# Tables of three on-chip sorts of graph edges: from one row of 832 chunks to eight columns over 128 partitions

**Trace summary.** The page is one execution under the profiler, slowest core; times in us unless marked ns, Lnnn a source line. Parts: engine busy times, 40 slices in busy tenths (PEclk is TensorE's granted clock), DMA queues, the critical chain, the costliest instruction groups (busy, mean ns, idle before and its releaser), DMA issues. The chain is left out here.

```text
span 7915.0 us, 120335 instructions
## 1 busy us (share of the span) xinstructions
PE 5430.0 (69%) x23622; PEld 3980.9 (50%) x23625; DVE 5308.3 (67%) x12633; ACT 2715.6 (34%) x10214; POOL 4371.6 (55%) x7065
## 2 busy tenths in 40 slices
PE   6265666634767676866666666799577777777798
PEld 4133333322444444335555555688455555555687
DVE  8677666676766675546666665774577777777666
ACT  1022222221322222224444444211455555565211
POOL 0377777726777776466666666100466666666311
PEclk8576676666777777877777777999788888888899
DMA  3132333323333333343343333355355555555411
GB/s 109 54 88 81 87 87 87 86 76 105 106 108 107 116 106 91 120 129 113 112 116 110 105 118 108 113 160 162 98 143 143 144 143 140 146 143 140 90 43 38
DMA packets 449612, 865.34 MB, mean 109 GB/s; under 512 B 78488, under 2 KB 284424, under 8 KB 448906
## 3 DMA queue, kind: packets, MB, share of 16 engines
q0 software_dynamic: 194048, 574.45, 26.3%
q1 hardware_dynamic: 238442, 251.25, 10.2%
q10 hardware_dynamic: 16416, 31.99, 1.2%
HBM read 718.55 MB, written 298.46 MB: 128 GB/s over the span
## 5 line engine op out<-in xcount | busy, mean ns | idle before, releaser
L860 PE MATMUL ps<-ring 128*128 x3528 | 1489.4, 547 | 1000.5 <-issue 304.9
L860 PEld LDWEIGHTS ps<-ring 128*128 128x128 f32 x3528 | 727.2, 252 | 1494.2 <-issue 1458.0
L1557 PE MATMUL ps<-big,ring 128*128 128x128 f32 x4928 | 959.8, 355 | 573.6 <-issue 246.6
L834 ACT CAST ring<-ohb 128x128 f32<-128x128 bf16 x1764 | 523.8, 298 | 2044.8 <-DVE ohb L797 1254.8
L1557 PEld LDWEIGHTS ps<-big,ring 128*128 128x128 f32 x4928 | 842.6, 253 | 682.0 <-issue 424.1
L761 POOL DMA_INDIRECT ring<-xl_d,idx x832 | 846.2, 1017 | 611.2 <-DVEq L580 263.5
L1481 POOL DMA_INDIRECT big<-x_d,idx x832 | 805.1, 968 | 572.8 <-ACT ring L1509 425.4
L1773 POOL DMA_INDIRECT ring<-kv_d,gidx x754 | 723.0, 959 | 609.0 <-issue 492.3
L761 POOL DMA_INDIRECT ring<-x_d,idx x832 | 835.3, 1004 | 314.2 <-issue 126.8
L797 DVE TENSOR_SCALAR ohb<-iotab,keyf,nbase 128x128 bf16<-128x128 bf16 x1764 | 588.8, 334 | 463.6 <-remote 174.0
L807 DVE TENSOR_TENSOR big<-big,ps 128x257 f32 (+1 forms) x1764 | 755.0, 428 | 209.8 <-issue 154.9
(11 more groups left out here) (428 smaller groups left out, 9885.8 us busy)
## 6 DMA issues: line engine op xcount, KB each, us to landing
bas_d<-big SPq DMA_DIRECT2D x1232, 128.0 KB
att_d<-wreg SPq DMA_DIRECT2D x464, 132.0 KB
big<-bas_d SPq DMA_DIRECT2D x49, 1024.0 KB, 5.6
x_d<-ring SPq DMA_DIRECT2D x147, 128.0 KB, 1.7
gh_d<-aside ACTq DMA_DIRECT2D x49, 384.0 KB
ring<-xl_d,idx POOLq DMA_INDIRECT x832
ring<-x_d,idx POOLq DMA_INDIRECT x832
big<-x_d,idx POOLq DMA_INDIRECT x832
```

The source lines that it names most:

```text
L834: S.copy(ohf[:, q % G1, :], ohb[:, q % G1, :]).then_inc(e["ohf"], 1)
L860: T.matmul(ps[k][:, 0:D], ohf[:, k, :], rows[:, slot, :].rearrange("p a d -> p (a d)"), start=True, stop=True)
L1557: last = nc.tensor.matmul(ps[c % BANKS2][:, 0:FW].rearrange("p (n h b) -> p n h b", n=NB, h=H)[:, :, h, :], xs[:, j, h * P:(h + 1) * P], w ...
```

**Timings so far.**

- median of three runs: 7899.04 us
- the profiled execution: 7916.77 us, span 7915.0 us
- TensorE busy, mean granted clock: 5430.0 us (69%), 0.803
- VectorE busy: 5308.3 us (67%)
- GpSimd busy: 4371.6 us (55%)
- ScalarE busy: 2715.6 us (34%)

**Task.**

```python
agg = segment_sum(x[src], dst); out = agg / deg @ W_l.T + b_l + x @ W_r.T           # layer 0
red = segment_sum(h[src] + relvectors[rel], dst); h = gru(red, h)                   # layer 1
out = relu(segment_sum(xw[src, rel_type] * norm, dst))                              # layer 2
e = exp(scores - m[src]); att = segment_sum(e / denom[src] * v[dst], src)           # layer 3
x = layernorm(x + layer(x))                                                         # after each
```

**Change tried.** The first and the last window of each chunk are read straight from the sorted words, as a column of eight per partition (`col_w`), with two elements of every 128. For `by_dst` and `by_rel` the first window of the next partition comes by one matmul with a shifted identity, the running sum goes over eight elements in each partition and then over the partitions by one matmul with an upper triangle. `by_src` uses the columns as they are. The comparison runs over eight columns of 128 chunks in place of seven. The row of the pieces' ends is no longer written by VectorE: a DMA on SyncE's queue sends it from the columns (104 partitions of eight). GpSimd's early gathers in layer 0 wait for `indexed`, which follows `idx`, and its 25th chunk also waits for that DMA.

```diff
 def sort_tables_dve:
             if s is not by_dst:
                 V.memset(s.to["tab"], 0)
+            windows = NP >> s.size
+            ends = s.final[0].bitcast(I32).rearrange("p (k e) -> p k e", e=P)[:, :, 0:P:P - 1]
+            q.link(V.tensor_scalar(col_i, ends, s.nshift, None, ALU.logical_shift_right))
+            q.link(V.tensor_scalar(col_i, col_i, -s.lift, None, ALU.add))
+            q.link(V.tensor_scalar(col_i, col_i, s.size, None, ALU.logical_shift_right))
+            q.link(V.tensor_copy(col_w, col_i))
+            q.link(V.tensor_scalar(col_w, col_w, float(windows - 1), None, ALU.min))
+            if s is not by_src:
+                dve.sem_inc(s.picked, 1)
+                q.link(V.memset(again, 0.0))
+                q.link(V.tensor_tensor(again[:, 0:7], last_col[:, 0:7], first_col[:, 1:8], ALU.is_equal))
+                dve.wait_ge(s.spread, s.nth + 1)
+                q.link(V.tensor_tensor(again[0:P - 1, 7:8], last_col[0:P - 1, 7:8], ps[4][0:P - 1, 0:1], ALU.is_equal))
+                q.link(V.tensor_tensor(again, again, col_more, ALU.mult))
+                q.link(V.tensor_tensor_scan(upto_col, again, col_zero, 0.0, ALU.add, ALU.add))
+                dve.sem_inc(s.ends, 1)
+                q.link(V.tensor_tensor(pend_col, last_col, upto_col, ALU.add))
+                q.link(V.tensor_tensor(pend_col, pend_col, again, ALU.subtract))
+                q.link(V.scalar_tensor_tensor(out=pend_col, in0=pend_col, scalar=1.0, in1=col_far, op0=ALU.add, op1=ALU.add))
+
             dve.wait_ge(s.columns, s.nth + 1)
...
             if s is by_dst:
                 q.link(V.tensor_scalar(to["idx"], kt, s.tbits, 8191, ALU.logical_shift_right, ALU.bitwise_and))
+                dve.sem_inc(s.indexed, 1)
...
-            dve.sem_inc(s.picked, 1)
...
-            dve.wait_ge(s.spread, s.nth + 1)
-            (copies of the four spread rows, shifts, casts and the clamp, each over 832 columns)
...
-                q.link(V.scalar_tensor_tensor(out=start[:, 1:NCK], in0=last[:, 0:NCK - 1], scalar=1.0, in1=first[:, 1:NCK], op0=ALU.add, op1=ALU.min))
-                q.link(V.scalar_tensor_tensor(out=count, in0=last, scalar=1.0, in1=start, op0=ALU.add, op1=ALU.subtract))
...
-                q.link(V.tensor_tensor_scan(end, count, first, 0.0, ALU.add, ALU.add))
...
-                q.link(V.tensor_copy(to["tab"][96:97, 0:NCK], end[96:97, :]))
...
+                q.link(V.tensor_copy(shared, again.unsqueeze(2).broadcast_to([P, COLT, P])))
+                dve.wait_ge(s.endcols, s.nth + 1)
+                q.link(V.tensor_tensor(pend_col, pend_col, ps[5][:, 0:1].broadcast_to([P, COLT]), ALU.add))
+                q.link(V.tensor_copy(pend_int, pend_col))
                 dve.sem_inc(s.ends, 1)
...
+        def sort_ends_sp(sp, s):
+            sp.wait_ge(s.ends, 2 * s.nth + 2)
+            sp.dma_start(s.to["tab"][96:97, 0:NCK], pend_int[0:NCK // COLT, :]).then_inc(wc_loaded, 16)
...
 def sort_pe:
-            T.matmul(ps[4][:, 0:512], ones[0:1, :], kf[0:1, 0:512], start=True, stop=True)
-            T.matmul(ps[5][:, 0:NCK - 512], ones[0:1, :], kf[0:1, 512:NCK], start=True, stop=True)
-            T.matmul(ps[6][:, 0:512], last_p[:, :], kf[:, 0:512], start=True, stop=True)
-            T.matmul(ps[7][:, 0:NCK - 512], last_p[:, :], kf[:, 512:NCK], start=True, stop=True).then_inc(s.spread, 1)
...
+            T.matmul(ps[4][0:P - 1, 0:1], ident[:, 1:P], col_w[:, 0, 0:1], start=True, stop=True).then_inc(s.spread, 1)
+            pe.wait_ge(s.ends, 2 * s.nth + 1)
+            T.matmul(ps[5][:, 0:1], upper[:, :], upto_col[:, 7:8], start=True, stop=True).then_inc(s.endcols, 1)
...
 def sum_gather_pool:
                     if layer == 0 and c + 1 == RING:
                         pool.wait_ge(by_dst.tabled, 1)
+                        pool.wait_ge(wc_loaded, 16 * 5)
```

More of the change, by code:

```diff
@@ L165, in program @@
         onesb = sb("onesb", [P, P], BF16)
-        last_p = sb("last_p", [P, P])
+        upper = sb("upper", [P, P])
+        cols = sb("cols", [P, 96])
         iota = sb("iota", [P, 128])
@@ L212, in __init__ @@
                 self.ge = scratch[:, 0:NCH].bitcast(BF16).rearrange("p (t q) -> p t q", t=GES)
-                self.shared = scratch[:, 1280:1280 + 7 * P // 2].bitcast(BF16).rearrange("p (t m) -> p t m", t=7)
-                self.hit = scratch[:, 0:7 * 64].bitcast(BF16).rearrange("p (k t w) -> p k t w", k=2, t=7)
+                held = (scratch.shape[1] - 1280) // (P // 2)
+                self.shared = scratch[:, 1280:1280 + held * P // 2].bitcast(BF16).rearrange("p (t m) -> p t m", t=held)
+                self.hit = scratch[:, 0:COLT * 64].bitcast(BF16).rearrange("p (k t w) -> p k t w", k=2, t=COLT)
                 row_e = self.rows[4]
@@ L219, in program @@
         GES = 2
+        COLT = WIDE // P
         aside = sb("aside", [P, 3 * WIDE])
@@ L222, in program @@
                           (big2[:, 4 * WIDE:5 * WIDE], big2[:, 5 * WIDE:6 * WIDE], big2[:, 6656:7680]),
-                          big2[:, 4 * WIDE:4 * WIDE + 4 * NCH], ring[:, 0:1728])
+                          big2[:, 4 * WIDE:4 * WIDE + 4 * NCH], ring[:, 0:1280 + COLT * P // 2])
         late_room = Room(ring[:, 6144:6144 + 2 * WIDE], None, [aside[:, k * WIDE:(k + 1) * WIDE] for k in range(3)],
@@ L227, in program @@
                           (big2[:, 4 * WIDE:5 * WIDE], big2[:, 5 * WIDE:6 * WIDE], big2[:, 6656:7680]),
-                          big2[:, 4 * WIDE:4 * WIDE + 4 * NCH], aside[:, 0:1728])
+                          big2[:, 4 * WIDE:4 * WIDE + 4 * NCH], aside[:, 0:1280 + COLT * P // 2])
         mask = big2[:, 6 * WIDE:6 * WIDE + WIDE // 2].bitcast(BF16)
         t32b = first_room.spare[:, 0:WIDE // 2].bitcast(BF16)
-        pend_col = small[:, 16:24]
-        first_col = small[:, 24:32]
+        col_i = cols[:, 0:16].bitcast(I32).rearrange("p (k e) -> p k e", k=8)
+        col_w = cols[:, 16:32].rearrange("p (k e) -> p k e", k=8)
+        col_far, col_more, col_zero, again, upto_col, pend_col = (cols[:, k:k + 8] for k in range(32, 80, 8))
+        pend_int = cols[:, 80:88].bitcast(I32)
+        first_col, last_col = col_w[:, :, 0], col_w[:, :, 1]
         REAL = 64
         iota_q = sb("iota_q", [P, NCH + 1])[:, :]
-        COLT = -(-CHUNKS // P)
         class Sort:
@@ L254, in program @@
             typed = sem("sort_typed")
+            indexed = typed
             def __init__(self, nth, node, other, kind, tbits, weight, size, pieces, to, room):
@@ L309, in sort_swap_act @@
                     act.dma_start(s.room.par_w[32 * quarter:32 * quarter + 32, :], s.at_leave[n][1][32 * frm:32 * frm + 32, :]).then_inc(s.swapped, 16)
+        wc_loaded = sem("wc_loaded")
         s_wcopy = sem("s_wcopy")
@@ L511, in sort_clear_dve, with even_groups @@
             dve.sem_inc(s.cleared, 1)
-        def even_groups(dve, s, q, first, last, n_tail):
+        def even_groups(dve, s, q):
             V = nc.vector
@@ L518, in even_groups @@
             thr, drop, pads, zero_w = s.room.thr, s.room.drop, s.room.pads, s.room.zero_w
[L519 to L523, removed]
+            q.link(V.tensor_tensor(pend_col, last_col, col_far, ALU.add))
+            q.link(V.tensor_tensor(upto_col, first_col, col_far, ALU.add))
             for t in range(COLT):
-                n = n_tail if t == COLT - 1 else P
-                V.tensor_scalar(hit[0:n, 0, t, 0:NT + 1], iota_q[0:n, 0:NT + 1], pend_col[0:n, t:t + 1], None, ALU.is_gt)
-                done = V.tensor_scalar(hit[0:n, 1, t, 0:NT], iota_q[0:n, 0:NT], first_col[0:n, t:t + 1], None, ALU.is_ge)
+                V.tensor_scalar(hit[:, 0, t, 0:NT + 1], iota_q[:, 0:NT + 1], pend_col[:, t:t + 1], None, ALU.is_gt)
+                done = V.tensor_scalar(hit[:, 1, t, 0:NT], iota_q[:, 0:NT], upto_col[:, t:t + 1], None, ALU.is_ge)
             done.then_inc(s.compared, 1)
@@ L549, in even_groups @@
             dve.sem_inc(s.ends, 1)
-            dve.wait_ge(s.endcols, s.nth + 2)
+            dve.wait_ge(s.endcols, s.nth + 1)
             V.tensor_copy(shared[:, 0, :], ps[0][:, 1:2].broadcast_to([P, P]))
@@ L585, in sort_tables_dve @@
                 q.link(V.tensor_copy(types, tmp))
-            windows = NP >> s.size
-            dve.wait_ge(s.spread, s.nth + 1)
[L589 to L599, removed]
             nq = s.pieces
             win = win_row[:, 0:nq]
-            n_tail = CHUNKS - (COLT - 1) * P
             if s is by_src:
-                even_groups(dve, s, q, first, last, n_tail)
+                even_groups(dve, s, q)
                 for k in range(0, nq, 512):
@@ L610, in sort_tables_dve @@
             else:
-                V.memset(start[:, 0:1], 0.0)
-                q.link(V.scalar_tensor_tensor(out=start[:, 1:NCK], in0=last[:, 0:NCK - 1], scalar=1.0, in1=first[:, 1:NCK], op0=ALU.add, op1=ALU.min))
-                q.link(V.scalar_tensor_tensor(out=count, in0=last, scalar=1.0, in1=start, op0=ALU.add, op1=ALU.subtract))
```

(63 more changed lines are left out.)

**Forecast.** The serial chain VectorE, TensorE, VectorE was taken to bound the three table stretches, with the layers' loops waiting. Gains of 21, 19 and 17 us sum to 57, less 3 us: predicted 7845 us, range 7824 to 7868 us.

**Effect.** New time over old: 0.9928, so faster.

| | before | after |
|---|---|---|
| median | 7902.34 us (6 runs, 7892.74 to 7914.74) | 7845.66 us (6 runs, 7837.71 to 7853.26) |
| span of the profiled execution | 7915.0 us | 7851.5 us |
| TensorE busy, mean granted clock | 5430.0 us, 0.803 | 5379.6 us, 0.806 |
| VectorE busy | 5308.3 us | 5277.6 us |

The ratio is 0.9928, 95% interval 0.9917 to 0.9939: 56.7 us less by the medians, 48 to 66 us by the interval. The two profiled executions are 63.5 us apart, as the one before lay 14.4 us above its median and the one after 7.6 us.

A forecast was written before the change was run, and what follows sets the result against it.

The forecast's parts named there:

- The comparisons would start at 288.5 us in the first table: First table: after 282.5 us six passes, a copy and two narrow operations remain, so comparisons start near 288.5, not 311.1 us.
- the copy that shares `again`: First table, before the comparisons: a remaining copy of about 1.1 us, beside six passes of about 0.6 us each.
- The narrow operations: All three tables: operations over 8 or 16 columns replace the rows of 832, at 0.15 to 0.25 us each.
- 21 us were counted for the first table, 19 for the second, 17 for the third: Time won per table: 22.5 less 1.5 us, 20.5 less 1.1 us, and 17 us; 57 us in all.
- The eighth round of comparison and matmul: Added round in the tables: about 1.5 us off the first table's gain, 1.1 us off the second's.
- 3 us would be lost in the first table: Start of layer 0's loop: only some 15 of GpSimd's 24 early chunks gathered by 305 us, so 3 us come off.
- The DMA of the ends would cost nothing: In the tables: the DMA of the ends is issued over 10 us before anyone needs it, at no cost.
- The granted clock would be the way to a slower kernel: TensorE over its 5430 us busy: a clock 1.5% lower costs about 80 us, giving 7920 us; chance of slower 0.03.

**Why the prediction was right.**

**The main cause.** The change took 56.7 us off (7902.34 to 7845.66 us) because the work on the tables of the three sorts is a serial chain through VectorE and TensorE with the edge loops waiting behind it, and the chain got shorter: 53.0 to 30.6 us for the first (end of the sort to the start of the loop), 54.1 to 34.1 us for the second, 53.6 to 36.4 us for the third, 59.6 us together. With the new code kept and 59 us of VectorE passes without a use put into the three places, the kernel took 1.0038 times the kernel before. It carried a mask, one register operation, ahead of each wait against a value from the tables, and the kernel before with the same masks took 1.0031 times the kernel before. The two are level: the gain is the stall's length and nothing beside it, within 14 us. With the change in the third table alone and the masks it took 1.0007 times, 19 us less than with the masks alone, for a stretch 17 us shorter.

**The comparisons would start at 288.5 us in the first table.** They started at 288.87 us. Two small differences met: the first wide pass began 1.0 us later than before (283.50 against 282.47 us), and from there it took 5.4 us where the forecast had 6.0, as the copy that shares `again` was put at about 1.1 us and took 0.69 us. The narrow operations were put at 0.15 to 0.25 us and nearly all took 0.17 us, whether they work on 7, 8 or 16 columns. The Trainium skill, page "VectorE: DVE Perf Modes", section "The TRN2 errata — SBUF-src ops pay a fixed extra latency per instruction", gives a measured fixed part of about 150 cycles at 0.96 GHz, beside its table's 58; an estimate by the former is 165 ns for 8 columns, by the latter 69 ns. The trace, with 0.17 us, agrees with the former.

**21 us were counted for the first table, 19 for the second, 17 for the third.** 22.4, 20.0 and 17.2 us were measured. The eighth round of comparison and matmul was put at 1.5 and 1.1 us; the rounds together took 11.6 us where seven took 10.9 in the first table, and 11.4 where they took 10.1 in the second, so a round more cost 0.7 and 1.3 us. In the first table that price is loose, as the same eight rounds took 9.0 us with 44 us of VectorE passes without a use ahead of them. In the second table the narrow operations and both hops to TensorE lie open, 3.1 us from the first of them (3124.62 us) to the first wide pass (3127.69 us), where 3 to 4 us were expected. In the third they are hidden under the wait for the transposed words, of which 10.42 us are left.

**3 us would be lost in the first table, as the loop starts with fewer gathers in hand.** The size holds at the start of the loop, the way is another. When the tables were ready near 305 us GpSimd had issued 16 gathers, where some 15 were forecast, and 20 when the loop started at 310.1 us. From there to the 25th gather it took 16.2 us and not 13.4 us as before. In the time between, VectorE waited 10.04 us for the inputs of the next sort, 7.43 us before. Their loads went out on SyncE's queue beside GpSimd's last four early gathers and took 9.5 us to issue (309.3 to 318.9 us), 4.5 us in the kernel before (330.8 to 335.3 us). With the first table held back by 22 and 44 us of such passes all 24 gathers came ahead of the loop again, the wait was 7.64 and 7.63 us and the way to the 25th gather 13.6 us. That the loads and the gathers get in each other's way is read from these traces; no run moves the loads alone. Whether the 2.7 us still count at the end is open: by the first gather of layer 1 the traces differ by up to 12 us (1509.4 us after the loop's start with the change, 1510.3 us before). The 22 us stall raised the time by 16 us and the 44 us stall by 40 us, each with 13 us of uncertainty, which fits a loss of 3 us as well as none.

**The DMA of the ends would cost nothing.** Right: it was issued at 288.81 us in the first table, 16 us ahead of the tables' last write, and nothing in the trace waits for it.

**The granted clock would be the way to a slower kernel.** It did not come: 0.806 after, 0.803 before.

The forecast had 57 us for the tables less 3 us, 54 us in all. The tables gave 59.6 us, 1.4, 1.0 and 0.2 us more than forecast in the three, and less the 2.7 us at the start of the loop that is 56.9 us, beside 56.7 us between the medians. So the forecast was short by about 3 us. It started from the median of the first three runs, 7899.04 us, and the median of six was 3.3 us higher. These two cancelled: that 7845 us fell within 1 us of the median of 7845.66 us is luck, as the executions of one kernel differ by 15 to 22 us; that it fell within 10 us is not.

**What to carry to other kernels.**

Where one engine's passes over a row are a serial chain that everything waits for, read the row's data where it first stands, spread over partitions, and do the bookkeeping on a few columns: a pass over 832 columns took 0.59 us here, one over 8 or 16 took 0.17 us, so a chain of narrow operations pays even with two hops to TensorE in it. To show that such a gain is the chain and nothing else, keep the new code and put passes without a use on the same engine in place of what went away. If a stall costs less than its length, look at what else was waiting: here one table's gain let the edge loop start while early gathers were still going out, and 2.7 of its 22.4 us were gone 16 us later. If all experiments must carry a common edit, measure that edit on both kernels: here it cost 24 us and hid a gain of 19 us until it was.

**What the runs showed that was not expected.**

A mask, one register operation ahead of a wait, made the kernel before 24 us slower (1.0031) and the changed one some 32 us (0.9968 against 0.9928). ScalarE's busy time in the changed kernel rose from 2714.9 to 2753.2 us, all of it between the second and the third table (800.6 to 839.7 us), a stretch that did not get longer (2344.2 to 2339.6 us). The stretch of layers 0 and 1 was 2813.7 us before, 2827.1 us with masks, and 2809.6 and 2829.1 us with the change; but it was 2814.4 us with the masks and the change in the third table alone, so single traces don't place the cost. How a single register operation for each wait comes to that was not followed.

The stretch between the second and the third table was 2339.6 to 2344.2 us in the five traces with the new second table and 2346.9 to 2350.1 us in the three with the old one, and the last stretch was 2312.2 to 2321.9 us against 2309.1 to 2315.1 us, the other way. The diff shows nothing that acts there. The two all but cancel, their cause is open, and with one trace of each kernel they may be chance.
